# The last two groups' shared down products in three fp32r products, 12 weight slots, and the last context rows asked for earlier

## What was changed

- The request for the last group's context rows stands ahead of the zeros for the sums and of the first expert weights.
- The down products of groups 2 and 3 are made as three fp32r products of high and low parts. ScalarE makes the high parts of the shared down weights (once) and of each activation chunk, VectorE the low parts by a subtraction.
- Units 33 and 34 (gate and up) move from the expert loop to before it, unit 18 from behind the output transposes of the last group to ahead of them, and one more unit stands ahead of its norm transposes.
- Twelve expert weight slots in place of 16; the weights of the other 20 experts are asked for after every 1.25 experts, not 16 after every 1.75. The buffers of two of the three loaded sums move.

```diff
-NPRE, NW, NX, NO = 5, 16, 8, 8
+NPRE, NW, NX, NO = 5, 12, 8, 8
...
-TWICE, LAST_BANKS = range(20, 33), 31
+TWICE, LAST_BANKS = range(20, 35), 31
 WARM = 6
-UNITS_EXPERT = range(33, 40)
-UNIT_STEP = {25: (33,), 27: (34,), 29: (35, 36, 37), 30: (38, 39)}
+UNITS_EXPERT = range(35, 40)
+
+SPLIT = 2
+HIGH_STEP, LOW_STEP = {1: (34,), 31: (35,)}, {2: (34,)}
+UNIT_STEP = {29: (35, 36, 37), 30: (38, 39)}
...
+        sums = [w[:, 0:B * L].rearrange("p (b l) -> p b l", l=L) for w in (shared, pre, arena[:, in_use:])]
...
         def in_y(n):
-            return n in TWICE and n < LAST_BANKS and (NJ * (n // UNITS) + n % UNITS) % 2 == 0
+            return n in TWICE and (n == LAST_BANKS + 2 or n < LAST_BANKS and (NJ * (n // UNITS) + n % UNITS) % 2 == 0)
+        def in_last(n):
+            return n in (LAST_BANKS, LAST_BANKS + 3)
         def gate_out(n):
-            return pd[:] if n == LAST_BANKS else Y[:, 0] if in_y(n) else pg[:]
+            return pd[:] if in_last(n) else Y[:, 0] if in_y(n) else pg[:]
         def up_out(n):
-            return pm[:] if n == LAST_BANKS else Y[:, 1] if in_y(n) else pu[:]
+            return pm[:] if in_last(n) else Y[:, 1] if in_y(n) else pu[:]
         def down_out(n):
             b = n % UNITS - NJ
+            if n // UNITS == G - 1:
+                return (pu, Y[:, 2], pg, pu)[b][:, 0:L]
             return ((Y[:, 2], Y[:, 3], pu, pg)[b] if n in TWICE else (pu, pg)[b % 2])[:, 0:L]
...
+            more_ctx(3)
...
-            more_ctx(3)
...
-                    sp.wait_ge(s["sum2_used"], 1)
+                    sp.wait_ge(s["gate_done"], NJ * G)
...
-            PACE = [7 * j // 4 for j in range(E - NW)]
+            PACE = [5 * j // 4 for j in range(E - NW)]
...
+            def swd_high():
+                act_e.wait_ge(s["swd_in"], 32)
+                act_e.wait_ge(s["o_ready"], NP_ * G)
+                act_e.wait_ge(s["oT_done"], 2 * G)
+                act_e.activation(swd_hi[:, 0:NF], swd[:, 0:NF], ACT.Copy)
+                act_e.activation(swd_hi[0:FR, NF], swd[0:FR, NF], ACT.Copy).then_inc(s["swd_high"], 1)
+
+            def act_high(n):
+                gs, j = n // UNITS, n % UNITS
+                act_e.wait_ge(s["act_ready"], NJ * gs + j + 1)
+                w = P if j < NF else FR
+                act_e.activation(act_hi[0:w, j], act[0:w, j], ACT.Copy).then_inc(s["act_high"], 1)
...
             t = G - 1
+            swd_high()
             token_rows(t)
             silu(LATE + 2)
+            silu(LATE + 3)
             xn_evac(t, 0)
             xn_evac(t, 1)
             for c in range(2):
                 xn_high(t, c)
+            act_high(20)
             lg_copy(t)
-            silu(LATE + 3)
+            silu(22)
             exps(t)
-            silu(LATE + 4)
+            act_high(21)
+            silu(23)
+            act_high(22)
             token_coef(t)
+            silu(24)
+            act_high(23)
             base_rows(t)
-            for n in range(LATE + 5, UNITS_EXPERT[0]):
+            silu(25)
+            act_high(24)
+            act_high(25)
+            silu(30)
+            for n in range(31, UNITS_EXPERT[0]):
                 silu(n)
+                act_high(n - 1)
...
+                for m in HIGH_STEP.get(e, ()):
+                    act_high(m)
...
+            def swd_low():
+                dve.wait_ge(s["swd_high"], 1)
+                dve.wait_ge(s["down_done"], GB * SPLIT)
+                dve.tensor_tensor(swd_lo[:, 0:NF], swd[:, 0:NF], f32(swd_hi[:, 0:NF]), ALU.subtract)
+                dve.tensor_tensor(swd_lo[0:FR, NF], swd[0:FR, NF], f32(swd_hi[0:FR, NF]), ALU.subtract).then_inc(s["swd_low"], 1)
+
+            def act_low(n):
+                gs, j = n // UNITS, n % UNITS
+                dve.wait_ge(s["act_high"], NJ * (gs - SPLIT) + j + 1)
+                w = P if j < NF else FR
+                dve.tensor_tensor(act_lo[0:w, j], act[0:w, j], f32(act_hi[0:w, j]), ALU.subtract).then_inc(s["act_low"], 1)
...
             use(LATE - 1)
+            use(LATE)
             x1(t, 0)
             x1(t, 1)
             token_stats(t)
             token_vars(t)
-            use(LATE)
+            use(LATE + 1)
             token_shift(t)
-            use(LATE + 1)
             use(LATE + 2)
+            use(LATE + 3)
+            swd_low()
+            act_low(20)
             top(t)
             top_index(t)
             top_masks(t)
-            use(LATE + 3)
+            use(LATE + 4)
             token_gates(t)
             token_ranks(t)
             token_slots(t)
-            for k in range(LATE + 4, UNITS_EXPERT[0]):
+            act_low(21)
+            for k in range(23, 26):
                 use(k)
+                act_low(k - 1)
+            act_low(25)
+            for k in range(26, UNITS_EXPERT[0]):
+                use(k)
+                if k > 30:
+                    act_low(k - 1)
...
+                for m in LOW_STEP.get(e, ()):
+                    act_low(m)
                 for m in UNIT_STEP.get(e, ()):
                     use(m)
+                    if m == 35:
+                        act_low(m)
...
-                elif n > LAST_BANKS and n in TWICE:
+                elif n == LAST_BANKS + 1:
                     pe.wait_ge(s["down_used"], GB * gs)
                 elif n in TWICE:
-                    pe.wait_ge(s["silu_done"], k - 1)
+                    pe.wait_ge(s["silu_done"], k - 2 if n > LAST_BANKS else k - 1)
...
+            def chunks(n, b, js):
+                for j in js:
+                    w = min(P, FS - j * P)
+                    for k in range(len(PARTS)):
+                        x_, w_ = PARTS[k]
+                        ins = pe.matmul(down_out(n), (act_lo, act_hi)[x_][0:w, j, b * S:(b + 1) * S], (swd_lo, swd_hi)[w_][0:w, j, :],
+                                        start=(j == 0 and k == 0), stop=(j == NJ - 1 and k == len(PARTS) - 1))
+                return ins
+
+
+            def down_two(gs):
+                n = UNITS * gs + NJ
+                pe.wait_ge(s["swd_low"], 1)
+                if gs == G - 1:
+                    pe.wait_ge(s["e_xT"], E)
+                for j in range(NF):
+                    pe.wait_ge(s["act_low"], NJ * (gs - SPLIT) + j + 1)
+                    chunks(n, 0, (j,))
+                chunks(n + 1, 1, range(NF))
+                pe.wait_ge(s["act_low"], NJ * (gs - SPLIT) + NJ)
+                for b in range(2):
+                    chunks(n + b, b, (NF,)).then_inc(s["down_done"], 1)
+
+            def down_split(gs, b):
+                n = UNITS * gs + NJ + b
+                if n not in TWICE:
+                    pe.wait_ge(s["down_used"], GB * gs + b - 1)
+                chunks(n, b, range(NJ)).then_inc(s["down_done"], 1)
+
             def unit(n):
                 gs, j = n // UNITS, n % UNITS
                 if j < NJ:
                     gate(gs, j)
                     up(gs, j)
-                else:
+                elif gs < SPLIT:
                     down(gs, j - NJ)
+                elif j == NJ:
+                    down_two(gs)
+                elif j > NJ + 1:
+                    down_split(gs, j - NJ)
...
             t = G - 1
+            unit(LATE)
             out_tr(t, 0)
             out_tr(t, 1)
-            unit(LATE)
             unit(LATE + 1)
             unit(LATE + 2)
+            unit(LATE + 3)
             xn_transposes(t, 0)
             xn_transposes(t, 1)
-            gate(2, 1)
+            gate(2, 2)
             logits(t)
-            up(2, 1)
-            unit(LATE + 4)
+            up(2, 2)
+            unit(LATE + 5)
             rank(t)
-            for n in range(LATE + 5, UNITS_EXPERT[0]):
+            for n in range(LATE + 6, UNITS_EXPERT[0]):
                 unit(n)
...
             def gate_up_e(e):
                 pe.wait_ge(gu_sem[e % NW], 32 * (e // NW) + 32)
                 pe.wait_ge(s["e_xT"], e + 1)
+                if e == 0:
+                    pe.wait_ge(s["act_ready"], NJ * (LAST_BANKS // UNITS) + LAST_BANKS % UNITS + 3)
                 if e >= 2:
                     pe.wait_ge(s["e_act"], e - 1)
                 for c in range(2):
@@ -1288,7 +1391,7 @@
             def a_tr(e):
                 pe.wait_ge(s["e_act"], e + 1)
                 if e == 0:
-                    pe.wait_ge(s["act_ready"], NJ * (LAST_BANKS // UNITS) + LAST_BANKS % UNITS + 1)
+                    pe.wait_ge(s["act_ready"], NJ * (LAST_BANKS // UNITS) + LAST_BANKS % UNITS + 4)
                 else:
                     pe.wait_ge(s["e_aT"], e)
                 for c in range(2):
```

More of the change, by code:

```diff
@@ L88, in flamingo_block @@
         e_sizes = [(NW - NPRE) * WSLOT, NX * ROW, NO * L, 2 * F, 2 * F, 2 * 2 * CAP, 2 * 2 * CAP, OHN]
-        n_arena = max(sum(c_sizes), sum(e_sizes))
+        n_arena = sum(e_sizes) + NJ * (GB * S + L) + 2 * OWN * L
+        assert n_arena >= sum(c_sizes)
         with nc.sbuf_tensor("arena", [P, n_arena], F32) as arena:
             pass
-        arena_sum = sb("arena_sum", [P, B * L])
```

(28 more changed lines are left out.)

## The program it belongs to

```python
# x, ctx: (16, 128, 256); 2048 tokens of 256 in the feed-forward
x = x + tanh(g_xattn) * longconv_attention(ctx, ctx, layernorm(x))
h = rmsnorm(layernorm(x)) * w_norm
w_topk, sel = top_k(softmax(h @ w_router), 4)      # 32 experts, at most 128 tokens of each
for e in range(32):                                # F = 176
    y[e] = (silu(buf[e] @ w_gate[e]) * (buf[e] @ w_up[e])) @ w_down[e]
routed = sum over the token's choices of w_topk * y[e]
shared = sigmoid(h @ w_shared_gate) * ((silu(h @ sw_gate) * (h @ sw_up)) @ sw_down)   # FS = 704
out = x + tanh(g_ffn) * (routed + shared)
```

## The kernel as it stood

| what | before |
|---|---|
| median of three runs | 329.66 us |
| the profiled execution's own time | 329.54 us |
| its span in the trace | 327.7 us |
| TensorE busy | 298.3 us (91%) |
| VectorE, ScalarE, GpSimd busy | 214.3, 124.2, 199.0 us |
| chain that ended last: PE, SyncE's queue, VectorE, DMA | 62%, 14%, 11%, 7% |

### One profiled run, no edit

One profiled execution on the slowest core, in us unless ns is written; L12 is line 12 of the kernel. 1 busy time (PEld: TensorE's weight loads), 2 busy tenths in 40 slices (PEclk: granted clock), 3 DMA queues, 4 the chain that ended last, 5 costly groups with the idle time before them and its releaser, 6 DMA issues.

```text
span 327.7 us, 5037 instructions
## 1 busy us (share of the span) xinstructions
PE 298.3 (91%) x1548; PEld 248.1 (76%) x1548; DVE 214.3 (65%) x518; ACT 124.2 (38%) x352; POOL 199.0 (61%) x233
## 2 busy tenths in 40 slices
PE   5799868982999999999879999989999999999992
PEld 4698768972899878898668876767777777786782
DVE  2689996982568997878971741234554454368886
ACT  3248344862246700157306840243333334231000
POOL 3999994814679868588177767506656665335000
PEclk9799987997899999999979999999999999999999
DMA  5997999996102102011038760139999999995886
GB/s 179 298 317 227 272 266 386 385 303 196 54 37 75 40 33 91 36 63 51 12 116 250 225 185 0 35 112 232 238 242 227 248 225 239 304 228 98 243 263 219
DMA packets 52970, 59.40 MB, mean 181 GB/s; under 512 B 6570, under 2 KB 48550, under 8 KB 52944
## 3 DMA queue, kind: packets, MB, share of 16 engines
q1 hardware_dynamic: 42272, 47.24, 47.7%
q0 software_dynamic: 7392, 8.69, 13.5%
q10 hardware_dynamic: 3280, 3.15, 2.9%
HBM read 36.83 MB, written 26.94 MB: 195 GB/s over the span
## 4 chain that ended last, share of the span: by engine, by line
PE 62%; SPq 14%; DVE 11%; DMA 7%; issue 3%; ACT 1%; DVEq 0%
PE Y L1285 12%; PE pg L1116 7%; PE pu L1116 6%; DMA arena<-in_ctx_dram 5%; PE Y L1304 4%; SPq L322 4%; PE pd L1304 4%; SPq L312 4%; PE pg L1164 4%; PE Y L1116 3%; SPq L318 3%; PE pu L1164 3%; DVE arena L809 3%; PE Y L1104 2%; PE Y L1276 2%
## 5 line engine op out<-in xcount | busy, mean ns | idle before, releaser
L418 POOL DMA_INDIRECT dispatched<-rows,dsu x64 | 63.6, 994 | 32.1 <-issue 21.0
L497 POOL DMA_INDIRECT expert_sum<-arena,ide x30 | 47.1, 1572 | 46.1 <-DVE arena L998 31.6
L408 POOL TENSOR_TENSOR arena<-arena 128x256 f32<-128x256 f32 x96 | 57.2, 631 | 4.1 <-ACT arena L511 3.7
L1104 PE MATMUL Y<-arena 128*128 128x192 f32 x128 | 33.6, 346 | 5.8 <-DVE arena L801 4.9
L809 DVE TENSOR_REDUCE arena<-arena 128x128 f32<-128x1024 f32 x32 | 38.7, 1211 | 0.2
L984 DVE TENSOR_TENSOR arena<-arena,Y 128x176 f32<-128x176 f32 x32 | 10.8, 338 | 39.9 <-ACT arena L715 37.2
L1106 PE MATMUL Y<-arena 128*128 128x192 f32 x128 | 32.7, 338 | 0.0
L1105 PE MATMUL Y<-arena 128*128 128x192 f32 x128 | 32.5, 337 | 0.0
L708 ACT ACTIVATE arena<-Y,wn 128x128 f32<-128x128 f32 x64 | 20.0, 364 | 29.5 <-PE Y L1276 29.4
L1104 PEld LDWEIGHTS Y<-arena 128*128 128x128 f32 x128 | 22.7, 198 | 9.4 <-issue 7.7
L1285 PE MATMUL Y<-arena 128*128 128x352 f32 x88 | 29.7, 460 | 0.0
(11 more groups left out here) (215 smaller groups left out, 672.2 us busy)
## 6 DMA issues: line engine op xcount, KB each, us to landing
expert_sum<-zrow SPq DMA_DIRECT2D x3, 2176.0 KB, 17.3
dispatched<-zrow SPq DMA_DIRECT2D x1, 4624.0 KB, 21.8
arena<-dispatched SPq DMA_DIRECT2D x32, 144.5 KB, 3.9
arena<-in_L_ffn_w_gate_dram SPq DMA_DIRECT2D x22, 176.0 KB, 2.9
arena<-in_L_ffn_w_up_dram SPq DMA_DIRECT2D x22, 176.0 KB, 4.0
arena<-in_L_ffn_w_down_dram SPq DMA_DIRECT2D x22, 176.0 KB
first_slots<-expert_sum SPq DMA_DIRECT2D x4, 512.0 KB, 5.5
arena_sum<-expert_sum SPq DMA_DIRECT2D x4, 512.0 KB, 5.8
```

The lines of the kernel that those rows point to most:

```text
L408: ins = pool.tensor_tensor(o[:, :, blk], i0, i1, ALU.mult)
L418: pool.indirect_dma_start(buf, bass.IndirectOffsetOnAxis(ap=dsu[:, t % 2, j:j + 1], axis=0), rows[:, t % 2, j // K, :], None, bounds_check ...
L497: pool.indirect_dma_start(accs[a], bass.IndirectOffsetOnAxis(ap=ide[:, e % NO:e % NO + 1], axis=0), ye[:, e % NO, :], None, compute_op=ALU ...
L1104: pe.matmul(yv[:, 0], TT[:, h, P:L], kvv[:, 0], start=True, stop=True)
```

## Timing with the edit

The kernel now needs 1.5% more time.

The changed kernel takes 334.07 us (median; 332.14 to 338.34), the kernel before 328.68 us on the same chip. The ratio is 1.0149, 95% interval 1.0113 to 1.0186: slower by about 5 us, where 315 us had been forecast. The ratio is that of the means, without the one slow execution of 338.34 us. The profiled execution has a span of 333.5 us (before: 327.7 us).

What follows compares the result with a forecast made beforehand. Bounds: convolution steps on TensorE, VectorE and GpSimd to 166 us; TensorE's units beside routing and sends to 213 us; then TensorE alone to 313 us. Savings of 7.5 + 0.5 + 6.8 = 14.8 us gave 315 us, between 310 and 322 us.

Steps and rivals of the forecast that it cites:

- 0.5 us in front of the experts: Before the experts: four split units save about 2.8 us, unit 18 fills a 3.1 us wait, two 2.75 us units come in.
- 6.8 us among them: In the experts: two units leaving (5.5 us) and four split downs (2.8 us), less 1.5 us given back, save 6.8 us.
- Two units leave the expert loop: 5.5 us saved: Expert stretch, 213 to 313 us, where TensorE alone was said to set the pace: two units leaving save 5.5 us.
- Two units of 2.75 us come in ahead, the split and unit 18 pay for them: Before the experts: two added units offset by 2.8 us from split downs and a filled 3.1 us wait; 0.5 us gained.
- the forecast 2.2 to 2.4 us: Down products of groups 2 and 3: a split unit takes 2.2 to 2.4 us, saving 0.6 to 0.8 us in each of eight.
- both ends were balanced: From 166 to 213 us, TensorE's units and the routing and sending of the last tokens end at about the same time.
- Sooner context rows: 7.5 us: Convolution, up to 166 us: a 6.7 us wait for rows plus slow restart costs about 8 us; 7.5 us counted as gained.
- The way to a slower time that was named: Expert stretch: 20 experts' weights make rows and weights late by some 0.7 us an expert, ending near 333 us; slower 0.04.

## Review

### Why the prediction was wrong

**The main cause.** The change took TensorE's work out of the last experts, where the adds into DRAM and the loads of the sums took nearly as long as TensorE, and put more of it in front of the experts, where TensorE was already as long as the chain of sends and row loads. In front of the experts TensorE came 4.9 us later (53.4 for 48.5 us from the last reduction to expert 0); behind the add of expert 22, the last before only two sums are in use, nothing was gained, and in the profiled execution 2.2 us were lost. The forecast had counted 7.5 us gained up to the end of the convolution, 0.5 us in front of the experts and 6.8 us among them; in the trace 1.2 us are gained, 4.9 us lost and 2.1 us lost there. With the two units put back among the experts the ratio fell from 1.015 to 1.003, with the downs in fp32 again to 1.000, with both to 0.999.

**"Two units leave the expert loop: 5.5 us saved" was the step that failed.** TensorE was busy all through that stretch, and it was taken as the limit for that reason. But the adds into DRAM run beside it in a chain of their own. From expert 23 on they go into two sums, an add waits for the last one into its sum, and two such adds stood 4.6 to 7.7 us apart. Experts 22, 23, 25 and 27 share one sum. From the add of expert 22 to the load of that sum it took 23.7 us before and 24.2 us after, though 5.5 us of units had left TensorE. With the units' products cut to a sixth in the kernel before, 4.6 us less work on TensorE, the time fell by only 0.4% (0.04 to 0.8%). The units had mostly filled time that the adds needed anyway. The changed kernel's adds from expert 22 on (start us, us, what; idle time ahead and its named end) show the same pace:

```profile
279.63 1.55 POOL L513 DMA_INDIRECT expert_sum<-arena,ide  x1 [0.86 <-DVE arena L1063]
287.34 1.54 POOL L513 DMA_INDIRECT expert_sum<-arena,ide  x1 [6.16 <-DVE arena L1063]
289.19 1.55 POOL L513 DMA_INDIRECT expert_sum<-arena,ide  x1 [0.30 <-issue]
294.88 1.54 POOL L513 DMA_INDIRECT expert_sum<-arena,ide  x1 [4.14 <-DMA expert_sum<-arena,ide]
```

The second of these names VectorE, but VectorE's rows of expert 23 were done at 281.9 us, so it is the earlier add, 7.7 us before, that was waited for. The Trainium skill, "DMA: Bandwidth & Descriptors", in its rules for kernel authors, says why such adds have to stand one behind the other: an accumulating DMA reads its destination and writes it later, so one into the same bytes must wait for the earlier one's semaphore. The waits in these rows agree; what happens without them was not tried.

VectorE met the sums too soon as well. Its order has it add the first loaded sum at expert 25, and with no unit in between it stood 4.03 us for the load, so that TensorE waited 2.8 us for VectorE. The products that add the last two experts waited 2.4 us for a low part and stood 0.21 us apart behind it, 0.12 us before the change. That these waits are the 2.2 us lost is not shown: with the units put back the 2.8 us wait is gone and the stretch is as long (53.8 us), and with only two blocks of ScalarE reordered in front of the experts, which leaves this stretch as changed, it took 52.2 us, 0.5 us more than before.

**"Two units of 2.75 us come in ahead, the split and unit 18 pay for them" had one term with the wrong sign.** Four split downs were to save 2.8 us. They took 14.9 us in place of 11.9 us, a loss of 3.0 us. The other two terms held: the units brought in 5.5 us, and unit 18 filled the 3.1 us wait for the last reduction. Together that is 5.4 us later, and the trace shows 4.9 us. The products kept their price roughly (2.53 us for a unit at full clock, a little above the forecast 2.2 to 2.4 us; fp32 2.98 us). What was left out was the supply of the low parts: each chunk goes from VectorE to ScalarE for the high part and back to VectorE for the low one. ScalarE, in program order, after (start us, us, what, idle time ahead):

```profile
188.58 0.63 ACT L586 ACTIVATE act_high<-shared 128x512 fp32r<-128x512 f32 x1 [1.54 <-DVE shared L862]
189.11 2.06 ACT L655 ACTIVATE x_sb<-x_sb,bb,ba 128x256 f32<-128x256 f32 x4
191.20 0.59 ACT L607 ACTIVATE silu<-pg 64x512 f32<-64x512 f32 x1
191.81 1.36 ACT L586 ACTIVATE act_high<-shared 128x512 fp32r<-128x512 f32 x2
```

The last two high parts stand behind 2.06 us of base rows and a silu. TensorE, meanwhile:

```profile
190.40 0.39 PE L1239 MATMUL Y<-swd_high,act_high 128*128 128x256 f32 x1 [0.58 <-DVE act_low L883]
...
193.29 0.39 PE L1239 MATMUL Y<-swd_high,act_high 128*128 128x256 f32 x1 [2.27 <-DVE act_low L883]
...
194.95 0.41 PE L1239 MATMUL Y<-swd_high,act_high 128*128 128x256 f32 x1
195.16 0.41 PE L1239 MATMUL Y<-swd_low,act_high 128*128 128x256 f32 x1
...
198.23 0.28 PE L1239 MATMUL pu<-swd_low,act_high 128*128 128x256 f32 x1
198.35 0.28 PE L1239 MATMUL pu<-swd_high,act_low 128*128 128x256 f32 x1
```

It waits 0.58 and 2.27 us, and behind that the products stand 0.21 us apart, at 198 us 0.12 us again: the clock had fallen from 2.4 to 1.2 GHz for most of that time, and the granted mean from 193 to 198 us is 0.66, after 1.00 up to 193 us. The Trainium skill, "TensorE: Matmul & The Clock Gate", Part 1, says that the throttled clock is the resting state and activity releases it; the rows agree, 0.21 us for a product after the waits and 0.12 us behind a run of products without one. With the base rows moved behind the high parts, TensorE's two waits fell from 2.8 to 1.4 us and the four downs took 13.4 us, so the late parts are one cause. How much they cost varies: with the units put back, the same downs in the unchanged order took 17.4 us, 4.02 us of it for one down at the lower clock. The rest of the difference to the fp32 downs' 11.5 us was not taken apart.

**That both ends were balanced had been seen and was not used.** The prediction said that units and sends end at about the same time in front of the experts, and still counted a saving there. The first rows are asked for at 210.99 us before and at 209.47 us after, and expert 0 starts at 213.05 and 216.80 us (SyncE's queue, after):

```profile
209.47 3.92 SPq L353 DMA_DIRECT2D arena<-dispatched  x8
```

With units and split both undone TensorE stands 3.7 us for these rows, and its granted clock from 208 to 214 us is 0.72, with 1.00 in the other kernels. TensorE work that only fills this wait costs nothing there; what goes beyond it makes the experts later. That fits the sizes: against the kernel with both undone, either part alone cost 0.1 to 0.4%, which is within the noise, and both together 1.6%.

**"Sooner context rows: 7.5 us" was right at the wait and wrong at the end of the stage.** The next reduction came 8.3 us sooner (77.48 for 85.80 us), the last one only 1.2 us (163.39 for 164.58 us). GpSimd, in program order, holds its sends behind a power that waits for ScalarE's statistics, and those had hardly moved. Before, then after (start us, us, what, idle time ahead):

```profile
71.85 1.01 POOL L397 TENSOR_TENSOR rq<-vq,neg_half 128x4 f32<-128x4 f32 x1 [7.64 <-ACT vq L550]
...
91.26 1.67 POOL L424 TENSOR_TENSOR rs<-vs,neg_half 128x8 f32<-128x8 f32 x1 [3.20 <-DVE vs L859]
```

```profile
70.88 1.01 POOL L413 TENSOR_TENSOR rq<-vq,neg_half 128x4 f32<-128x4 f32 x1 [7.65 <-ACT vq L566]
...
87.06 1.67 POOL L440 TENSOR_TENSOR rs<-vs,neg_half 128x8 f32<-128x8 f32 x1
```

The query power came 1.0 us sooner; the tokens' power, behind six sends and two sets of products, came 4.2 us sooner, and GpSimd stood 3.2 us ahead of it before and not at all after. The context stall had hidden GpSimd's backlog. In the profiles of five variants with the rows moved the last reduction came 2.0 to 3.7 us sooner, so the 1.2 us of this one is a low value, but all are far below 8.3 us. The same line moved alone gained 0.9% (0.5 to 1.3%), not 2.3%. How the gain fades behind 100 us is seen only in when the reductions start; which waits take it was not shown.

**The way to a slower time that was named did not happen.** It was weights and rows coming late among the experts, by some 0.7 us an expert, a price that no row gave. From expert 0 to the add of expert 22 it took 62.83 us after and 62.96 us before, at 244 GB/s in place of 225. That the 333 us it named lie near the measured 334.07 us is chance.

**What stays open.** With both parts undone, but twelve slots, denser requests and moved buffers kept, the ratio is 0.999 (0.995 to 1.003), with only the context rows moved 0.991 (0.987 to 0.995). Whether the slots and buffers cost the difference of about 2.5 us is not settled, since these intervals touch and the two profiled spans are equal (325.3 us). A part of it may be the lower clock after the 3.7 us wait for rows: the stretch from expert 0 to the add of expert 22 took 64.6 us there, 63.0 us with only the context rows moved.

### What to carry to other kernels

A busy engine is not the only limit of a stretch when another chain ends at the same place: before work is moved, each chain that runs beside it (here sends and row loads in front, adds and loads of sums behind) has to be timed from mark to mark, and the longest can be shortened with profit only down to the next one. Work that fills the time of such a chain is nearly free where it stands and can cost its full length elsewhere. When a product is made cheaper by splitting its operands, the sum needs the hops of the last chunk through the other engines, in their program order, beside the products.

### What the runs showed of the hardware

- An indirect add into DRAM landed in 6.2 us (median; 2.9 to 19.2 us) after the change and in 5.2 us (2.6 to 18.6) before it, while GpSimd was busy only 1.55 us with issuing one. Behind the add of expert 22, where they go into two sums, adds into the same sum stood 4.6 to 7.7 us apart, not 1.55.
- After waits of 0.58 and 2.27 us, TensorE's fp32r products of 256 columns stood 0.21 us apart, not 0.12 (granted clock 0.66 from 193 to 198 us, 1.00 from 198 us on). In the variant with the units among the experts the granted clock was 0.50 from 193 to 198 us, the lower level of 1.2 GHz, and one down of 18 products took 4.02 us there, not 2.53.
- After a wait of 3.7 us for rows, in the variant with both parts undone, the granted clock was 0.72 from 208 to 214 us, and the first two experts' gate and up products took 2.35 and 1.31 us, not 1.19.
